# One stream of 128 scan steps in place of a loop over eight chunks, in a state-space scan on all engines

## The chip, the core and the metric

The kernel runs on one core of a Trainium2 chip. The metric is device time in microseconds (us) of one execution of the whole program, as the median of several runs. Engines are named as the profile names them: PE is TensorE (matmuls) and PEld its weight loads, DVE is VectorE, ACT is ScalarE, POOL is GpSimd, SP is SyncE.

## The reference, cut to what matters

The program is a graph network of four layers over 3327 nodes with 128 features. The change lies in the first layer, which ends in a selective state-space scan along the nodes. Cut to that scan:

```python
u   = silu(conv(x_part)); dt = softplus(...); B, C = ...        # L x 256, L x 256, L x 16, L x 16
dA  = exp(dt[:, :, None] * A[None])                             # L x 256 x 16
dBu = dt[:, :, None] * B[:, None, :] * u[:, :, None]
def step(hst, inp):
    dAt, dBut, Ct = inp
    hst = dAt * hst + dBut                                      # 256 x 16 state
    return (hst, hst @ Ct)
_, ys = lax.scan(step, zeros, (dA, dBu, C))
y = (ys + u * D_skip) * silu(z)
x = x + y @ w_out                                               # the layer's residual
```

The other layers (two graph convolutions, three attention heads, gated units, a top-p attention in two rounds) are not touched.

## The kernel before, in words

The stage is `mamba_scan` (L779 to L924). The 256 inner channels lie on 128 partitions in two halves `m`; the nodes lie along the free dimension, 3328 columns cut into `NCH` = 8 chunks of `CW` = 416. The state index n runs over `DS` = 16. A **step** is one (chunk, n): 128 steps in all. Buffers `b = n % 2` alternate, so two steps are in flight. In one step:

- PE spreads row n of B and row n of C over all partitions with two small bfloat16 matmuls (`spread_b` L803, `spread_c` L808) into the PSUM tiles `bb` and `cc`.
- ACT makes `dA` for both halves with two Exp (L864, L865), copies `cc` to `cs` (L868), and keeps the last column of the preceding step's H as the next chunk's starting state (`keep_last` L856, L859).
- DVE multiplies DTU by the spread B in place (`inputs` L879, L884) and runs two scans along the columns into H (`scans` L886, L894).
- POOL multiplies H by `cs` into HC (tile HT in the profile, L848).
- PE adds HC over the 16 steps of a chunk into the PSUM tile `y` with an identity matmul (L832, "the sums").

Once in a chunk follow `gate` (L896: DVE, L901 and L903, from `y` to `yz`), `project` (L813: PE, L816, from `yz` back into `y`) and `update` (L905: DVE, L908, adds it to XT). These stand in the next chunk's first steps: `gate(i-1)` after `inputs` of n = 1, `update(i-1)` after `scans` of n = 1, `project(i-1)` on PE after the spreads of n = 2.

The order is written out by hand on each engine, with semaphores between them. On PE a chunk (`chunk` L819) begins with the spreads of n = 0 and n = 1; then, for each n, come the spreads of n + 2 while n + 2 < 16, and the sums of n. So inside a chunk spreads run two steps ahead of the sums, and at its end the last two sums go without spreads.

PE and DVE write chunk 0 out with constants and run chunks 1 to 7 in a hardware loop (L835, L921). ACT and POOL loop over all eight (L853, L842). In a loop the values waited for are worked out in registers. Each semaphore is first raised by one (`opens` L124, L128) and each wait asks for one more. `signal` (L118) raises a semaphore and waits for it on the same engine. `apart` (L131) is a no-op between a wait and an instruction.

Of the kernel before, what the change touches and what calls it, by code (L numbers as in the profile page):

```python
# [15 lines left out]
ACT = mybir.ActivationFunctionType  # L16
ALU = mybir.AluOpType
AX = mybir.AxisListType.X
ds = bass.ds

N = 3327
P = 128
T = (N + P - 1) // P
NP = T * P
CW = 416
NCH = NP // CW
# [6 lines left out]
DS = 16  # L33
# [79 lines left out]
def loaded(u, rounds):  # L113

    return 16 * rounds + 1 + (16 if isinstance(u, int) and u == T - 1 else 0)


def signal(eng, op, sem, value):  # L118

    op.then_inc(sem, 1)  # L120
    eng.wait_ge(sem, value + 1)


def opens(eng, *sems):  # L124

    for s in sems:
        for one in s if isinstance(s, (list, tuple)) else (s,):
            eng.sem_inc(one, 1)  # L128


def apart(eng):  # L131

    eng.nop(nofuse=True)
# [10 lines left out]
@contextmanager  # L144
def stage(nc, name):

    with ExitStack() as ctx:
        st = Stage(nc, name, ctx)  # L150
        with nc.Block() as st.block:
            yield st
        HELD.extend(st.all)
        if len(HELD) > MOST_HELD:
            clear(nc, HELD)
# [623 lines left out]
def mamba_scan(nc, k):  # L779

    with stage(nc, "scan") as st:
        dA, H = (st.sb(w, [P, 2, 2, CW]) for w in ("dA", "H"))
        last = st.sb("last", [P, DS, 2])

        HC = k.HT[:, 0:4 * CW].rearrange("p (a b c) -> p a b c", a=2, b=2)
        yz = k.HT[:, 4 * CW:6 * CW].rearrange("p (b c) -> p b c", b=2)
        bb, cc = st.ps("bb", [P, 2, 2, BANK]), st.ps("cc", [P, 2, BANK])  # L790
        y = st.ps("y", [P, 2, BANK])
        s_bb, s_cc, s_dA, s_scan, s_dB, s_hc, s_y = (st.sems(w, 2) for w in ("bb", "cc", "dA", "scan", "dB", "hc", "y"))
        s_last, s_cs = st.sems("last", 2), st.sems("cs", 2)
        cs = st.sb("cs", [P, 2, CW])
        s_yz, s_wo, s_xt, s_own = st.sem("yz"), st.sem("wo"), st.sem("xt"), st.sem("own")
        HALF = DS // 2
        skip = VCOL["L0_gnn_D_skip"]

        @st.block.tensor
        def _(pe):  # L800
            opens(pe, s_bb, s_cc, s_y, s_wo)

            def spread_b(i, n):  # L803
                b, u = n % 2, i * HALF + n // 2
                pe.wait_ge(s_scan[b], 2 * u + 1)
                pe.matmul(bb[:, b, 1, :CW], k.sel[:, n, :], k.BC[:, ds(i * CW, CW)], start=True, stop=True).then_inc(s_bb[b], 1)

            def spread_c(i, n):  # L808
                b, u = n % 2, i * HALF + n // 2
                pe.wait_ge(s_cs[b], u + 1)  # L810
                pe.matmul(cc[:, b, :CW], k.sel[:, DS + n, :], k.BC[:, ds(i * CW, CW)], start=True, stop=True).then_inc(s_cc[b], 1)

            def project(i):  # L813
                pe.wait_ge(s_yz, i + 2)
                for m in range(2):
                    op = pe.matmul(y[:, 0, :CW], k.wout[:, m, :], yz[:, m, :], start=m == 0, stop=m == 1)  # L816
                op.then_inc(s_wo, 1)

            def chunk(i, first):  # L819
                for n in range(2):  # L820
                    spread_b(i, n)
                    spread_c(i, n)
                for n in range(DS):
                    if n + 2 < DS:
                        spread_b(i, n + 2)
                        spread_c(i, n + 2)
                    if n == 0 and not first:
                        project(i - 1)
                        pe.wait_ge(s_xt, i + 1)
                    pe.wait_ge(s_hc[n % 2], i * HALF + n // 2 + 2)  # L830
                    for m in range(2):
                        op = pe.matmul(y[:, m, :CW], k.ident[:], HC[:, n % 2, m, :], start=n == 0, stop=n == DS - 1)  # L832
                    op.then_inc(s_y[n % 2], 1)
            chunk(0, True)
            with pe.Fori(1, NCH) as i:  # L835
                chunk(i, False)
            project(NCH - 1)

        @st.block.gpsimd
        def _(g):  # L840
            opens(g, s_hc)
            with g.Fori(0, NCH) as i:  # L842
                for n in range(DS):
                    b, u = n % 2, i * HALF + n // 2
                    g.wait_ge(s_scan[b], 2 * u + 3)
                    g.wait_ge(s_cs[b], u + 2)
                    g.wait_ge(s_y[b], u + 1)
                    g.tensor_tensor(HC[:, b], H[:, b], cs[:, b:b + 1, :].to_broadcast([P, 2, CW]), ALU.mult).then_inc(s_hc[b], 1)  # L848

        @st.block.scalar  # L850
        def _(a):
            opens(a, s_dA, s_last, s_cs)
            with a.Fori(0, NCH) as i:  # L853
                cols = ds(i * CW, CW)

                def keep_last(n):  # L856
                    b, u = n % 2, i * HALF + n // 2
                    a.wait_ge(s_scan[b], 2 * u + 3)
                    signal(a, a.activation(last[:, n, :], H[:, b, :, CW - 1], ACT.Copy), s_last[b], u + 1)  # L859
                for n in range(DS):  # L860
                    b, u = n % 2, i * HALF + n // 2
                    a.wait_ge(s_scan[b], 2 * u + 1)
                    apart(a)
                    a.activation(dA[:, b, 0, :], k.DT[:, 0, cols], ACT.Exp, scale=k.alog[:, 0, n:n + 1]).then_inc(s_dA[b], 1)  # L864
                    a.activation(dA[:, b, 1, :], k.DT[:, 1, cols], ACT.Exp, scale=k.alog[:, 1, n:n + 1]).then_inc(s_dA[b], 1)  # L865
                    a.wait_ge(s_cc[b], u + 2)
                    a.wait_ge(s_hc[b], u + 1)
                    a.activation(cs[:, b, :], cc[:, b, :CW], ACT.Copy).then_inc(s_cs[b], 1)  # L868
                    if n:
                        keep_last(n - 1)  # L870
                keep_last(DS - 1)

        @st.block.vector
        def _(v):
            opens(v, s_dB, s_scan, s_yz, s_xt)
            own = Counter(v, s_own)
            own(v.memset(last[:], 0.0))

            def inputs(i, n):  # L879
                b, u = n % 2, i * HALF + n // 2  # L880
                v.wait_ge(s_bb[b], u + 2)
                v.wait_ge(s_scan[b], 2 * u + 1)
                apart(v)
                v.tensor_tensor(bb[:, b, :, :CW], k.DTU[:, :, ds(i * CW, CW)], bb[:, b, 1:2, :CW].to_broadcast([P, 2, CW]), ALU.mult).then_inc(s_dB[b], 1)  # L884

            def scans(i, n):  # L886
                b, u = n % 2, i * HALF + n // 2
                v.wait_ge(s_dB[b], u + 2)
                v.wait_ge(s_dA[b], 2 * (u + 1) + 1)
                v.wait_ge(s_hc[b], u + 1)  # L890
                v.wait_ge(s_last[b], u + 1)
                apart(v)
                for m in range(2):
                    v.tensor_tensor_scan(H[:, b, m, :], dA[:, b, m, :], bb[:, b, m, :CW], last[:, n, m:m + 1], ALU.mult, ALU.add).then_inc(s_scan[b], 1)  # L894

            def gate(i):  # L896
                cols = ds(i * CW, CW)
                for b in range(2):
                    v.wait_ge(s_y[b], (i + 1) * HALF + 1)
                for m in range(2):  # L900
                    own.start(v.scalar_tensor_tensor(yz[:, m, :], k.U[:, m, cols], k.vec[:, skip + m:skip + m + 1], y[:, m, :CW], ALU.mult, ALU.add))  # L901
                v.wait_ge(s_own, own.but())
                signal(v, v.tensor_tensor(yz, yz, k.ZS[:, :, cols], ALU.mult), s_yz, i + 1)  # L903

            def update(i):  # L905
                cols = ds(i * CW, CW)
                v.wait_ge(s_wo, i + 2)
                signal(v, v.tensor_tensor(k.XT[:, cols], k.XT[:, cols], y[:, 0, :CW], ALU.add), s_xt, i + 1)  # L908

            def chunk(i, first):  # L910
                inputs(i, 0)
                for n in range(DS):
                    scans(i, n)
                    if n == 1 and not first:
                        update(i - 1)
                    if n + 1 < DS:
                        inputs(i, n + 1)
                    if n == 0 and not first:
                        gate(i - 1)
            chunk(0, True)  # L920
            with own.loop(NCH - 1, 2) as i:  # L921
                chunk(i + 1, False)
            gate(NCH - 1)
            update(NCH - 1)  # L924


# [1089 lines left out]
```

## Time and profile before

| | |
|---|---|
| time, median of 3 runs | 4197.45 us (4194.86 to 4202.59) |
| the profiled execution's own time | 4194.63 us |
| its span in the profile | 4192.9 us, 53,989 instructions |
| mean granted TensorE clock over the span | 0.898 of 2.4 GHz |
| the scan stage in the span | from 464 us to 944 us |

The whole program takes its time on several engines in turn (PE 75% of the span, DVE 74%, ACT 50%, POOL 11%), so the share of the whole span says little about this stage. The stage is read from the windows view (busy time of each engine in a stretch), the waits (who waited for whom), the timeline (instructions in order of time, with the idle time ahead of each and what ended it) and the DMA view.

### The profile page before, as it was taken

The numbers are of one execution on the slowest core, as the hardware profiler recorded it, in microseconds if no ns is written. First come the engines' busy times: TensorE is split into PE (matmuls) and PEld (weight loads), VectorE is DVE, ScalarE is ACT, GpSimd is POOL, SyncE is SP. The second block draws the span as 40 slices with busy tenths as digits, with TensorE's granted clock in tenths as the row PEclk, the third lists the DMA queues.
The fourth block names the chain that finished last, engine by engine and source line by source line (L and its number), as shares of the span: only waits on it lengthen the run. The fifth ranks groups of instructions, "written<-read, shape, count | busy, mean of one in ns | idle before, by whom it ended". The sixth has DMA issues, their size and how long they took to land. (4 is left out here: it accounts for less than half of the span.)

```text
span 4192.9 us, 53989 instructions
## 1 busy us (share of the span) xinstructions
PE 3161.5 (75%) x18163; PEld 2528.1 (60%) x18163; DVE 3097.9 (74%) x5415; ACT 2100.9 (50%) x3636; POOL 441.2 (11%) x283
## 2 busy tenths in 40 slices
PE   5996566667979858889999768877677477777575
PEld 4982222226867638889999446666565366556464
DVE  4765888882134459978888579988884899999894
ACT  3556555542010036668788455555453455655452
POOL 2000355550000000000000001110110010110010
PEclk7997898898989979999999989999899689889798
DMA  4970000004534336678888011111110011111111
GB/s 162 411 311 0 0 0 0 0 0 185 238 130 163 131 130 229 241 268 286 297 299 275 17 49 66 66 66 66 50 66 33 33 66 50 50 66 50 49 50 33
DMA packets 54060, 490.78 MB, mean 117 GB/s; under 512 B 9736, under 2 KB 16654, under 8 KB 27566
## 3 DMA queue, kind: packets, MB, share of 16 engines
q1 hardware_dynamic: 47008, 442.71, 28.7%
q10 hardware_dynamic: 6800, 45.04, 2.7%
q8 instruction: 118, 1.93, 0.2%
q14 instruction: 134, 1.10, 0.1%
HBM read 416.08 MB, written 71.64 MB: 116 GB/s over the span
## 5 line engine op out<-in xcount | busy, mean ns | idle before, releaser
L1427 PE MATMUL topp_ps<-ident,topp_E 128*128 128x128 f32 x1352 | 230.1, 333 | 295.5 <-DVE topp_rm L1775 293.1
L1427 PEld LDWEIGHTS topp_ps<-ident,topp_E 128*128 128x128 f32 x1352 | 199.7, 175 | 321.7 <-DVE topp_rm L1775 295.8
L1303 ACT ACTIVATE heads_PT<-heads_ps 128x512 f32<-128x512 f32 (+1 forms) x546 | 309.7, 567 | 119.3 <-PE heads_ps L1317 105.0
L1503 ACT ACTIVATE topp_PT<-topp_ps 128x512 f32<-128x512 f32 (+1 forms) x364 | 206.4, 567 | 322.4 <-PE topp_ps L1427 315.1
L832 PE MATMUL scan_y<-HT,ident 128*128 128x416 f32 x512 | 226.5, 567 | 133.0 <-POOL HT L848 127.7
L848 POOL TENSOR_TENSOR HT<-scan_H,scan_cs 128x832 f32<-128x832 f32 x128 | 254.3, 1986 | 612.1 <-DVE scan_H L894 612.1
L1407 PE MATMUL topp_mix<-topp_AT,SWl 128*128 128x256 f32 x1352 | 316.0, 393 | 1.4 <-DMA topp_AT<-adjT 1.4
L1317 PE MATMUL heads_ps<-ident,heads_L 128*128 128x128 f32 x2028 | 249.8, 283 | 82.5 <-DVE heads_L L1265 81.5
L1326 PE MATMUL heads_acc<-SW,heads_PT 128*128 128x128 f32 x2704 | 310.5, 275 | 0.0
L1326 PEld LDWEIGHTS heads_acc<-SW,heads_PT 128*128 128x128 f32 x2704 | 306.2, 192 | 0.0
L1239 DVE CUSTOM_DVE_ANT_0 heads_L<-heads_M,EP 128x3328 f32<-128x3328 bf16 x78 | 282.7, 3625 | 30.5 <-DMA heads_M<-masks 17.3
L1407 PEld LDWEIGHTS topp_mix<-topp_AT,SWl 128*128 128x128 f32 x1352 | 268.9, 199 | 57.5 <-issue 18.1
L1317 PEld LDWEIGHTS heads_ps<-ident,heads_L 128*128 128x128 f32 x2028 | 233.1, 146 | 89.8 <-DVE heads_L L1265 89.5
L894 DVE TENSOR_TENSOR_SCAN scan_H<-scan_dA,scan_last,scan_bb 128x416 f32<-128x416 f32 x256 | 262.6, 1068 | 27.1 <-DVE scan_bb L884 16.8
L1638 DVE MAX8 topp_C<-OT 128x8 f32<-128x208 f32 x880 | 248.6, 360 | 5.7
L1488 ACT ACTIVATE topp_E<-topp_lg 128x416 f32<-128x416 f32 (+1 forms) x416 | 214.7, 516 | 71.4 <-PE topp_lg L1418 43.2
L1294 ACT ACTIVATE heads_L<-heads_L,heads_nml 128x3328 f32<-128x3328 f32 x78 | 239.5, 3071 | 2.5
L832 PEld LDWEIGHTS scan_y<-HT,ident 128*128 128x128 f32 x512 | 93.9, 202 | 238.5 <-POOL HT L848 177.2
L1494 ACT ACTIVATE topp_E<-topp_E,topp_nmx 128x3327 f32<-128x3327 f32 x52 | 159.5, 3068 | 131.1 <-DVE topp_nmx L1570 130.8
L1772 DVE SCALAR_TENSOR_TENSOR topp_E<-topp_E,topp_thr 128x3327 f32<-128x3327 f32 x52 | 191.6, 3684 | 42.9 <-issue 25.9
L1603 DVE SCALAR_TENSOR_TENSOR topp_junk<-topp_E,topp_tau 128x2400 bf16<-128x2400 f32 x78 | 212.1, 2719 | 4.8 <-POOL topp_tau L1552 2.4
L1418 PE MATMUL topp_lg<-F,QT 128*128 128x416 f32 x416 | 161.2, 537 | 60.4 <-ACT topp_E L1488 58.8
(391 smaller groups left out, 6482.5 us busy)
## 6 DMA issues: line engine op xcount, KB each, us to landing
topp_AT<-adjT SPq DMA_DIRECT2D x52, 1664.0 KB, 6.5
heads_row<-in_adj SPq DMA_DIRECT2D x27, 1663.5 KB, 8.1
adjT<-gcn_AT ACTq DMA_DIRECT2D x13, 3328.0 KB, 16.4
gcn_AT<-adjT SPq DMA_DIRECT2D x13, 3328.0 KB, 10.5
gat_AT<-adjT SPq DMA_DIRECT2D x13, 3328.0 KB, 10.5
heads_M<-masks SPq DMA_DIRECT2D x52, 832.0 KB, 6.4
gcn_row<-in_adj SPq DMA_DIRECT2D x25, 1663.5 KB, 13.6
XT<-in_adj SPq DMA_DIRECT2D x24, 1663.5 KB, 7.9
```

The lines of the kernel that those rows point to most:

```text
L832: op = pe.matmul(y[:, m, :CW], k.ident[:], HC[:, n % 2, m, :], start=n == 0, stop=n == DS - 1)
L848: g.tensor_tensor(HC[:, b], H[:, b], cs[:, b:b + 1, :].to_broadcast([P, 2, CW]), ALU.mult).then_inc(s_hc[b], 1)
L894: v.tensor_tensor_scan(H[:, b, m, :], dA[:, b, m, :], bb[:, b, m, :CW], last[:, n, m:m + 1], ALU.mult, ALU.add).then_inc(s_scan[b], 1)
L1239: own(v.tensor_tensor_reduce(out=L[:, b, :], in0=M[:, m, :], in1=k.EP[h % 2][:], scale=1.0, scalar=-3e38, op0=ALU.add, op1=ALU.max, accum_ ...
L1294: signal(a, a.activation(L[:, b, :], L[:, b, :], ACT.Exp, bias=nml[:, b:b + 1], accum_out=rs[:, b:b + 1]), s_P, w + 1)
L1303: signal(a, a.activation(PT[:, 4 * g:4 * g + n, :], ps[:, g, 0:n * P].rearrange("p (t w) -> p t w", w=P), ACT.Copy), s_ev, 7 * w + g + 1)
L1317: op = pe.transpose(ps[:, g, q * P:(q + 1) * P], L[:, b, j * P:(j + 1) * P], k.ident[:])
L1326: op = pe.matmul(acc[:, 0], PT[:, j, :], SW[h % 2][:, j, :], start=j == 0, stop=j == T - 1)
L1407: op = pe.matmul(mix[:, 0:PW], XF[:, half * HALF + j, :], AT[:, j, :], start=half + j == 0, stop=False)
L1427: op = pe.transpose(ps[:, g % 3, r * P:(r + 1) * P], E[:, b, q, j * P:(j + 1) * P], k.ident[:])
L1488: signal(a, a.activation(E[:, b, q, j * CW:j * CW + n], lg[:, (NCH * q + j) % 3, :n], ACT.Copy, accum_out=part[:, b, q, j:j + 1]), s_z, NC ...
L1638: done.start(v.max(parts[:, s, :], W[:, s * SW:(s + 1) * SW]))
```

## The change

The loops are gone on all engines. The steps are numbered w = 0 to 127 (`ALL`), with chunk w // 16 and n = w % 16, and are written out with constants. `opens` and the plus ones fall away; waits for zero are left out at the first use of a buffer. On PE the spreads of step w + 2 come ahead of the sums of step w throughout, so that the spreads of a chunk's first two steps come ahead of the last two sums of the chunk before. On ACT `keep_last` of a chunk's last step comes after the three activations of the next chunk's first step, and no longer waits for itself; ACT waits for all of them at the very end. The order on DVE and POOL is unchanged. `signal_at` is `signal` without the plus one. The core of the diff:

```diff
+def signal_at(eng, op, sem, value):
+
+    op.then_inc(sem, 1)
+    eng.wait_ge(sem, value)
...
         s_last, s_cs = st.sems("last", 2), st.sems("cs", 2)
         cs = st.sb("cs", [P, 2, CW])
         s_yz, s_wo, s_xt, s_own = st.sem("yz"), st.sem("wo"), st.sem("xt"), st.sem("own")
-        HALF = DS // 2
+        ALL = NCH * DS
         skip = VCOL["L0_gnn_D_skip"]
+
+        def chunk_of(w):
+            return slice(w // DS * CW, (w // DS + 1) * CW)
 
         @st.block.tensor
         def _(pe):
-            opens(pe, s_bb, s_cc, s_y, s_wo)
-
-            def spread_b(i, n):
-                b, u = n % 2, i * HALF + n // 2
-                pe.wait_ge(s_scan[b], 2 * u + 1)
-                pe.matmul(bb[:, b, 1, :CW], k.sel[:, n, :], k.BC[:, ds(i * CW, CW)], start=True, stop=True).then_inc(s_bb[b], 1)
-
-            def spread_c(i, n):
-                b, u = n % 2, i * HALF + n // 2
-                pe.wait_ge(s_cs[b], u + 1)
-                pe.matmul(cc[:, b, :CW], k.sel[:, DS + n, :], k.BC[:, ds(i * CW, CW)], start=True, stop=True).then_inc(s_cc[b], 1)
+            def spreads(w):
+                b, u, n = w % 2, w // 2, w % DS
+                if u:
+                    pe.wait_ge(s_scan[b], 2 * u)
+                pe.matmul(bb[:, b, 1, :CW], k.sel[:, n, :], k.BC[:, chunk_of(w)], start=True, stop=True).then_inc(s_bb[b], 1)
+                if u:
+                    pe.wait_ge(s_cs[b], u)
+                pe.matmul(cc[:, b, :CW], k.sel[:, DS + n, :], k.BC[:, chunk_of(w)], start=True, stop=True).then_inc(s_cc[b], 1)
 
             def project(i):
-                pe.wait_ge(s_yz, i + 2)
+                pe.wait_ge(s_yz, i + 1)
                 for m in range(2):
                     op = pe.matmul(y[:, 0, :CW], k.wout[:, m, :], yz[:, m, :], start=m == 0, stop=m == 1)
                 op.then_inc(s_wo, 1)
-
-            def chunk(i, first):
-                for n in range(2):
-                    spread_b(i, n)
-                    spread_c(i, n)
-                for n in range(DS):
-                    if n + 2 < DS:
-                        spread_b(i, n + 2)
-                        spread_c(i, n + 2)
-                    if n == 0 and not first:
-                        project(i - 1)
-                        pe.wait_ge(s_xt, i + 1)
-                    pe.wait_ge(s_hc[n % 2], i * HALF + n // 2 + 2)
-                    for m in range(2):
-                        op = pe.matmul(y[:, m, :CW], k.ident[:], HC[:, n % 2, m, :], start=n == 0, stop=n == DS - 1)
-                    op.then_inc(s_y[n % 2], 1)
-            chunk(0, True)
-            with pe.Fori(1, NCH) as i:
-                chunk(i, False)
+                pe.wait_ge(s_xt, i + 1)
+
+            spreads(0)
+            spreads(1)
+            for w in range(ALL):
+                n = w % DS
+                if w + 2 < ALL:
+                    spreads(w + 2)
+                if n == 0 and w:
+                    project(w // DS - 1)
+                pe.wait_ge(s_hc[w % 2], w // 2 + 1)
+                for m in range(2):
+                    op = pe.matmul(y[:, m, :CW], k.ident[:], HC[:, w % 2, m, :], start=n == 0, stop=n == DS - 1)
+                op.then_inc(s_y[w % 2], 1)
             project(NCH - 1)
 
         @st.block.gpsimd
         def _(g):
-            opens(g, s_hc)
-            with g.Fori(0, NCH) as i:
-                for n in range(DS):
-                    b, u = n % 2, i * HALF + n // 2
-                    g.wait_ge(s_scan[b], 2 * u + 3)
-                    g.wait_ge(s_cs[b], u + 2)
-                    g.wait_ge(s_y[b], u + 1)
-                    g.tensor_tensor(HC[:, b], H[:, b], cs[:, b:b + 1, :].to_broadcast([P, 2, CW]), ALU.mult).then_inc(s_hc[b], 1)
+            for w in range(ALL):
+                b, u = w % 2, w // 2
+                g.wait_ge(s_scan[b], 2 * u + 2)
+                g.wait_ge(s_cs[b], u + 1)
+                if u:
+                    g.wait_ge(s_y[b], u)
+                g.tensor_tensor(HC[:, b], H[:, b], cs[:, b:b + 1, :].to_broadcast([P, 2, CW]), ALU.mult).then_inc(s_hc[b], 1)
 
         @st.block.scalar
         def _(a):
-            opens(a, s_dA, s_last, s_cs)
-            with a.Fori(0, NCH) as i:
-                cols = ds(i * CW, CW)
-
-                def keep_last(n):
-                    b, u = n % 2, i * HALF + n // 2
-                    a.wait_ge(s_scan[b], 2 * u + 3)
-                    signal(a, a.activation(last[:, n, :], H[:, b, :, CW - 1], ACT.Copy), s_last[b], u + 1)
-                for n in range(DS):
-                    b, u = n % 2, i * HALF + n // 2
-                    a.wait_ge(s_scan[b], 2 * u + 1)
+            def keep_last(w):
+                b = w % 2
+                a.wait_ge(s_scan[b], 2 * (w // 2) + 2)
+                a.activation(last[:, w % DS, :], H[:, b, :, CW - 1], ACT.Copy).then_inc(s_last[b], 1)
+
+            for w in range(ALL):
+                b, u, n = w % 2, w // 2, w % DS
+                if u:
+                    a.wait_ge(s_scan[b], 2 * u)
                     apart(a)
-                    a.activation(dA[:, b, 0, :], k.DT[:, 0, cols], ACT.Exp, scale=k.alog[:, 0, n:n + 1]).then_inc(s_dA[b], 1)
-                    a.activation(dA[:, b, 1, :], k.DT[:, 1, cols], ACT.Exp, scale=k.alog[:, 1, n:n + 1]).then_inc(s_dA[b], 1)
-                    a.wait_ge(s_cc[b], u + 2)
-                    a.wait_ge(s_hc[b], u + 1)
-                    a.activation(cs[:, b, :], cc[:, b, :CW], ACT.Copy).then_inc(s_cs[b], 1)
-                    if n:
-                        keep_last(n - 1)
-                keep_last(DS - 1)
+                for m in range(2):
+                    a.activation(dA[:, b, m, :], k.DT[:, m, chunk_of(w)], ACT.Exp, scale=k.alog[:, m, n:n + 1]).then_inc(s_dA[b], 1)
+                a.wait_ge(s_cc[b], u + 1)
+                if u:
+                    a.wait_ge(s_hc[b], u)
+                a.activation(cs[:, b, :], cc[:, b, :CW], ACT.Copy).then_inc(s_cs[b], 1)
+                if w:
+                    keep_last(w - 1)
+            keep_last(ALL - 1)
+            for b in range(2):
+                a.wait_ge(s_last[b], ALL // 2)
 
         @st.block.vector
         def _(v):
-            opens(v, s_dB, s_scan, s_yz, s_xt)
             own = Counter(v, s_own)
             own(v.memset(last[:], 0.0))
 
-            def inputs(i, n):
-                b, u = n % 2, i * HALF + n // 2
-                v.wait_ge(s_bb[b], u + 2)
-                v.wait_ge(s_scan[b], 2 * u + 1)
+            def inputs(w):
+                b, u = w % 2, w // 2
+                v.wait_ge(s_bb[b], u + 1)
+                if u:
+                    v.wait_ge(s_scan[b], 2 * u)
                 apart(v)
-                v.tensor_tensor(bb[:, b, :, :CW], k.DTU[:, :, ds(i * CW, CW)], bb[:, b, 1:2, :CW].to_broadcast([P, 2, CW]), ALU.mult).then_inc(s_dB[b], 1)
-
-            def scans(i, n):
-                b, u = n % 2, i * HALF + n // 2
-                v.wait_ge(s_dB[b], u + 2)
-                v.wait_ge(s_dA[b], 2 * (u + 1) + 1)
-                v.wait_ge(s_hc[b], u + 1)
-                v.wait_ge(s_last[b], u + 1)
+                v.tensor_tensor(bb[:, b, :, :CW], k.DTU[:, :, chunk_of(w)], bb[:, b, 1:2, :CW].to_broadcast([P, 2, CW]), ALU.mult).then_inc(s_dB[b], 1)
+
+            def scans(w):
+                b, u, n = w % 2, w // 2, w % DS
+                v.wait_ge(s_dB[b], u + 1)
+                v.wait_ge(s_dA[b], 2 * (u + 1))
+                if u:
+                    v.wait_ge(s_hc[b], u)
+                    v.wait_ge(s_last[b], u)
                 apart(v)
                 for m in range(2):
                     v.tensor_tensor_scan(H[:, b, m, :], dA[:, b, m, :], bb[:, b, m, :CW], last[:, n, m:m + 1], ALU.mult, ALU.add).then_inc(s_scan[b], 1)
 
             def gate(i):
-                cols = ds(i * CW, CW)
+                cols = slice(i * CW, (i + 1) * CW)
                 for b in range(2):
-                    v.wait_ge(s_y[b], (i + 1) * HALF + 1)
+                    v.wait_ge(s_y[b], (i + 1) * DS // 2)
                 for m in range(2):
                     own.start(v.scalar_tensor_tensor(yz[:, m, :], k.U[:, m, cols], k.vec[:, skip + m:skip + m + 1], y[:, m, :CW], ALU.mult, ALU.add))
                 v.wait_ge(s_own, own.but())
-                signal(v, v.tensor_tensor(yz, yz, k.ZS[:, :, cols], ALU.mult), s_yz, i + 1)
+                signal_at(v, v.tensor_tensor(yz, yz, k.ZS[:, :, cols], ALU.mult), s_yz, i + 1)
 
             def update(i):
-                cols = ds(i * CW, CW)
-                v.wait_ge(s_wo, i + 2)
-                signal(v, v.tensor_tensor(k.XT[:, cols], k.XT[:, cols], y[:, 0, :CW], ALU.add), s_xt, i + 1)
-
-            def chunk(i, first):
-                inputs(i, 0)
-                for n in range(DS):
-                    scans(i, n)
-                    if n == 1 and not first:
-                        update(i - 1)
-                    if n + 1 < DS:
-                        inputs(i, n + 1)
-                    if n == 0 and not first:
-                        gate(i - 1)
-            chunk(0, True)
-            with own.loop(NCH - 1, 2) as i:
-                chunk(i + 1, False)
+                cols = slice(i * CW, (i + 1) * CW)
+                v.wait_ge(s_wo, i + 1)
+                signal_at(v, v.tensor_tensor(k.XT[:, cols], k.XT[:, cols], y[:, 0, :CW], ALU.add), s_xt, i + 1)
+
+            inputs(0)
+            for w in range(ALL):
+                i, n = divmod(w, DS)
+                scans(w)
+                if n == 1 and i:
+                    update(i - 1)
+                if w + 1 < ALL:
+                    inputs(w + 1)
+                if n == 0 and i:
+                    gate(i - 1)
             gate(NCH - 1)
             update(NCH - 1)
```

## Rows read from the trace of the kernel before

**Rows 1.** Windows view, chunk 2: busy us (instructions) by engine, PEclk is the granted clock.

```profile
581.46:641.41 59.95, 37.37 (x100) 16.12 (x100) 50.65 (x52) 31.29 (x66) 31.81 (x16) 0.91 0.00 0
```

**Rows 2.** Waits of DVE, scan stage, then whole span: us in total, times, longest us.

```profile
DVE scan_bb L884 <- PE scan_bb L806: 30.6, 8, 4.3
DVE scan_H L894 <- DVE scan_bb L884: 16.8, 56, 0.3
DVE XT L908 <- PE scan_y L816: 9.7, 8, 1.8
...
DVE topp_E L1772 <- issue: 25.9, 9, 4.1
```

**Rows 3.** Timeline from chunk 1 into 2: start, us, engine, line, xcount [idle before <-releaser].

```profile
573.85 2.05 DVE L894 TENSOR_TENSOR_SCAN scan_H<-scan_dA,scan_last,scan_bb 128x416 f32<-128x416 f32 x2
...
576.86 1.28 ACT L864 ACT_TABLE_LOAD   x1 [0.66 <-ACT scan_last L859]
577.97 1.66 PE L832 MATMUL scan_y<-HT,ident 128*128 128x416 f32 x4 [1.26 <-POOL HT L848]
...
580.12 1.03 DVE L884 TENSOR_TENSOR scan_bb<-DTU,scan_bb 128x832 f32<-128x832 f32 x1 [4.22 <-PE scan_bb L806]
```

**Rows 4.** Timeline of chunk 2's first steps, DVE and PE.

```profile
581.46 2.05 DVE L894 TENSOR_TENSOR_SCAN scan_H<-scan_dA,scan_last,scan_bb 128x416 f32<-128x416 f32 x2 [0.32 <-DVE scan_bb L884]
...
583.57 0.35 PE L806 MATMUL scan_bb<-BC,sel 96*128 x1 [3.23 <-DVE scan_H L894]
...
584.35 1.20 DVE L901 SCALAR_TENSOR_TENSOR HT<-U,vec,scan_y 128x416 f32<-128x416 f32 x2
...
586.76 3.14 PE L816 MATMUL scan_y<-HT,wout 128*128 128x416 f32 x4 [2.66 <-DVE HT L903]
586.84 2.05 DVE L894 TENSOR_TENSOR_SCAN scan_H<-scan_dA,scan_last,scan_bb 128x416 f32<-128x416 f32 x2
...
590.02 0.59 DVE L908 TENSOR_TENSOR XT<-XT,scan_y 128x416 f32 x1 [1.14 <-PE scan_y L816]
...
592.17 2.05 DVE L894 TENSOR_TENSOR_SCAN scan_H<-scan_dA,scan_last,scan_bb 128x416 f32<-128x416 f32 x2 [0.30 <-DVE scan_bb L884]
```

**Rows 5.** Timeline of DVE, steps of chunk 2, then of chunk 0.

```profile
595.46 2.05 DVE L894 TENSOR_TENSOR_SCAN scan_H<-scan_dA,scan_last,scan_bb 128x416 f32<-128x416 f32 x2
...
598.73 2.05 DVE L894 TENSOR_TENSOR_SCAN scan_H<-scan_dA,scan_last,scan_bb 128x416 f32<-128x416 f32 x2 [0.30 <-DVE scan_bb L884]
...
504.87 2.05 DVE L894 TENSOR_TENSOR_SCAN scan_H<-scan_dA,scan_last,scan_bb 128x416 f32<-128x416 f32 x2
...
507.98 2.05 DVE L894 TENSOR_TENSOR_SCAN scan_H<-scan_dA,scan_last,scan_bb 128x416 f32<-128x416 f32 x2
```

**Rows 6.** Timeline of the end of the stage, DVE and PE.

```profile
933.27 2.05 DVE L894 TENSOR_TENSOR_SCAN scan_H<-scan_dA,scan_last,scan_bb 128x416 f32<-128x416 f32 x2
...
939.22 1.21 DVE L901 SCALAR_TENSOR_TENSOR HT<-U,vec,scan_y 128x416 f32<-128x416 f32 x2 [3.89 <-PE scan_y L832]
...
941.54 1.66 PE L816 MATMUL scan_y<-HT,wout 128*128 128x416 f32 x4 [2.43 <-DVE HT L903]
...
943.31 0.59 DVE L908 TENSOR_TENSOR XT<-XT,scan_y 128x416 f32<-128x416 f32 x1 [1.83 <-PE scan_y L816]
```

**Rows 7.** Windows view of a chunk's first steps and of the end of the stage.

```profile
585.00:594.80 9.80, 7.27 (x11) 3.33 (x12) 7.80 (x9) 2.26 (x6) 3.16 (x3) 0.50 0.00 0
...
930.00:944.00 14.00, 6.78 (x17) 2.71 (x16) 7.84 (x9) 1.40 (x4) 5.00 (x3) 1.00 0.00 0
```

**Rows 8.** Line L128 (the body of `opens`) at the start of the stage.

```profile
L128 PEldq EVENT_SEMAPHORE  x7: 51/51/51, 464.1 to 465.0; - x7
```

**Rows 9.** DMA queues of instructions, whole span, then 522 to 942 us.

```profile
q8 instruction: 118, 1.93, 0.2%
q14 instruction: 134, 1.10, 0.1%
...
q14 instruction: 1, 0.01, 0.0%
```

## The prediction

> **What bounds the stage now.** I read the windows view first, one window to a chunk, to see which engine is full. In chunk 2 [rows 1] DVE is busy for 50.65 of 59.95 us, POOL for 31.81, PE for 37.37, ACT for 31.29; no data moves by DMA. DVE sets the pace, and what a chunk can lose is DVE's idle time. The waits of DVE come next [rows 2]: three groups hold nearly all of it. It waits for a spread of B eight times (30.6 us, up to 4.3 each), for its own `inputs` ahead of the scans 56 times (16.8 us, 0.3 each), and for `project` eight times (9.7 us). The timeline shows where each lies. (1) At a chunk's border [rows 3] the step that starts at 573.85 is followed by the next at 581.46, 7.61 us later: PE's last sums (577.97 plus 1.66 us) wait for POOL, the new chunk's spreads stand behind them, and DVE idles 4.22 us for the spread. (2) Inside a looped chunk, every second step takes 3.27 us from scan to scan (595.46 to 598.73), with 0.30 idle ahead of the next scan; in chunk 0, where DVE's waits are constants, a step takes 3.11 (504.87 to 507.98) [rows 5]. ACT and POOL loop in chunk 0 too, so the 0.16 us is DVE's own: the 56 waits are eight in each of the seven looped chunks, where the value waited for changes. (3) In the second step of a chunk `update` waits 1.14 us for `project`, which takes 3.14 us [rows 4]; at the end of the stage the same matmuls take 1.66 [rows 6]. The granted clock is 0.50 (1.2 GHz) in the first stretch and 1.00 (2.4 GHz) in the second [rows 7].
>
> **The border.** The spreads of the next chunk's first two steps move ahead of the last two sum pairs on PE; no DMA moves with them, and nothing in the stage issues one. The first waits for the scans of n = 14 alone, which end a whole step before DVE wants it, as inside a chunk, and what it waits for besides, ACT's copy of n = 14, comes before that step's end there too. So the border step should take 3.11 in place of 7.61: 4.50 times 7 borders is **31.5 us** (that they are alike is in rows 2: 7 times 4.22 of the 30.6, and the eighth wait is the stage's first). What they are moved past: the sums behind them wait for POOL, which starts on H after the same scan that the spread waits for and needs some 2 us, so the spreads (0.35 us each [rows 4]) lie in that time and delay nothing. `keep_last` of n = 15 moves behind three activations on ACT; what it keeps is read only a chunk later, and the semaphore of its buffer is asked for two steps later, as inside a chunk: nothing.
>
> **The waits as constants.** Of the eight slow steps in each looped chunk, six lie outside (1) and (3): 6 times 7 times 0.16 is **6.7 us**. That POOL and ACT lose register work too is worth nothing, since neither is full [rows 1].
>
> **The first two steps.** From 581.46 to 586.84 (5.38) they hold `gate`, busy throughout, and stay. From 586.84 to 592.17 (5.33) there are 0.16 of registers and the 1.14 of waiting; the next step, to 595.46, has 0.18 over 3.11, a spread that comes late behind sums at the low clock [rows 4, 5]. Whether these go hangs on the clock. Before the slow `project` PE stood idle 3.23 us, did spreads of well under 1 us, and stood idle 2.66 more [rows 4]; before the fast one it did sums, stood idle 2.43, and kept 2.4 GHz [rows 6, 7]. After the change the first gap is gone, since sums go on through the border. From rows 6, DVE's last scans start at 933.27 and `gate` can start 5.95 us later; counted from n = 15's scans, DVE would reach `gate` after one step and from scan to gate as now (584.35 less 581.46): 3.11 plus 2.89, or 6.00 us. So the sums are done just when DVE comes, and `project` follows 2.41 us after `gate` starts (584.35 to 586.76). With two spreads in between PE idles some 2 us, under the 2.43 that kept the clock. At 2.4 GHz `project` delivers after 1.77 us (941.54 to 943.31), so 4.18 after `gate` starts. DVE, with 2.49 to its next scans (584.35 to 586.84) and 2.05 of them, comes at 4.54: no wait. I take the row that is nearest, the end of the stage. The gain is then 0.16 plus 1.14 plus 0.18, 1.48 times 7: 10.4 us; at 1.2 GHz everywhere it is 0.16 times 7, or 1.1. As the gap is close to one that kept the clock, and PE does less before `project` than in the middle of a chunk, I count two chunks of seven as still slow: 10.4 less 2 times 1.32 is **7.7 us**.
>
> **The start.** PE's seven increments in `opens` run from 464.1 to 465.0 [rows 8], then comes the first spread; without them it can come up to 0.9 us earlier. ACT's and DVE's own go too. Bounds 0 and 0.9; I take **0.8**, since all engines start together.
>
> **The tables.** ACT loads its table once a chunk, at the loop's head (1.28 us [rows 3]); without a loop one load should be left and seven go. I price that at nothing: the load at 576.86 ends at 578.14, and DVE's idle time ends on the spread at 580.12, not on ACT [rows 3]; the border has already been counted. The Trainium skill, "ScalarE: Activation LUTs", section "What ACT_TABLE_LOAD costs", puts a switch at about 1.28 us of load and 1.38 of drain; seven at 2.66 would take a further 18.6 us off, some 4132. The load agrees with this trace, and the row on the spread is why I don't add it.
>
> **Code.** Straight code has to be fetched as it goes, loops did not: one packet came from 522 to 942 us [rows 9]. Over the whole span 53,989 instructions took 252 packets, 214 each. A chunk runs 334 busy instructions (100, 100, 52, 66 and 16 in rows 1), the stage 2,700, and I estimate that waits double that: some 5,000, so about 23 packets in 430 us, one in 19 us, where the whole kernel takes one in 17. I price them at zero: DVE and PE are written out in chunk 0 already, and a step there takes its 3.11 us. The upper bound is rival 4.
>
> **The sum.** 31.5 + 6.7 + 7.7 + 0.8 = 46.7 us. The profiled execution took 4194.63 us, so it becomes 4147.9. The median of the runs is 2.8 higher, 4197.45; against it the forecast is **4150 us**. The bounds of the sum: the clock kept at all starts and 0.9 at the start gives 49.5, lost at all and nothing at the start 39.3.
>
> **The rivals.**
> 1. The low clock stays at every chunk's start: 40.1 us with 0.8 at the start, so 4157. For it: PE idles 2 us before and about 1 after `project`, at each chunk. Against it: rows 6. Chance 0.25.
> 2. `gate` waits for the last sums. Now they are long done when DVE comes; then they end within 0.05 us of it (6.00 against 5.95). If they ran at 1.2 GHz, 3.14 for 1.66, that is 1.4 us at 7 starts, 10 us less gain: 4160. Against it: sums inside a chunk run at 2.4 GHz. Chance 0.10.
> 3. A wait for a constant costs DVE as much as the registers did: 6.7 us and 7 times 0.16 are not gained, 4158. Against it: chunk 0's 3.11. Chance 0.05.
> 4. Slower than before: fetches stall DVE. Each of some 23 would have to hold it for over 2 us to eat the gain. The longest stop of DVE that the profile puts down to issue alone is 4.1 us [rows 2]; at that price they cost 94 us, 4150 plus 94, 4244. It decides if a block comes only when the one before is used up. Chance 0.03.
> 5. The seven table loads do stand on the path, beside the border: 7 times 1.28, 9 us more, 4141. Against it: the order of ends in rows 3. Chance 0.03.
> 6. The spreads, though ahead in the list, still come late, as they wait for something that the last sums release; the border stays and only 6.7 and 0.8 are gained: 4190, within 0.2%. Against it: inside a chunk the same order runs without a wait. Chance 0.02.
>
> **The numbers.** The forecast has the rest, 0.52. A measurement of this kernel can tell about 0.2% (8 us) from no change. Cases 1, 2, 3, 5 and the forecast are faster by more, 0.95; case 6 is the same, 0.02; case 4 is slower, 0.03. The range goes from 4140 (all of the 49.5 and a little, or case 5) to 4164 (case 1 or 2 and a run that lies some us high, as the three runs of before differ by 8): it leaves out cases 4 and 6 and the ends of others.
>
> **What would show it.** Scan starts 3.11 us apart through each border, and DVE's group of waits for the spread of B down from 30.6 to about 1 us; no 0.30 ahead of every second scan; `project` at 1.66 us and no wait at `update` where PEclk stays 1.00, 3.14 and 1.1 where it falls; `gate` starting 6.0 us after the scans of n = 15 start; one table load; a chunk of about 53 us with DVE busy for 95% of it; some twenty packets of instructions and no DVE idle time at them. A border step over 4 us, or steps over 3.2 us in mid-chunk, would make the forecast wrong.

## The result and the profile after

The median goes from 4197.36 us (4194.86 to 4202.59, 4 runs) to **4133.45 us** (4132.31 to 4134.51, 4 runs): a ratio of 0.9847 [0.9835, 0.9859], faster by 63.9 us. The forecast was 4150 with a range down to 4140, so the gain is larger than any of its cases had it. The profiled execution of after took 4134.51 us (span 4132.5, 53,241 instructions, mean granted clock 0.903), 60.1 less than that of before.

First the stage. DVE's timeline of after, through the border from chunk 0 to chunk 1 (answers to [rows 3, 4]), and the stage's last instruction ([rows 6]):

```profile
514.99 2.05 DVE L897 TENSOR_TENSOR_SCAN scan_H<-scan_dA,scan_last,scan_bb 128x416 f32<-128x416 f32 x2
516.96 1.01 DVE L886 TENSOR_TENSOR scan_bb<-DTU,scan_bb 128x832 f32<-128x832 f32 x1
518.10 2.05 DVE L897 TENSOR_TENSOR_SCAN scan_H<-scan_dA,scan_last,scan_bb 128x416 f32<-128x416 f32 x2
...
520.98 1.20 DVE L904 SCALAR_TENSOR_TENSOR HT<-U,vec,scan_y 128x416 f32<-128x416 f32 x2
...
523.37 2.05 DVE L897 TENSOR_TENSOR_SCAN scan_H<-scan_dA,scan_last,scan_bb 128x416 f32<-128x416 f32 x2
525.67 0.59 DVE L911 TENSOR_TENSOR XT<-XT,scan_y 128x416 f32<-128x416 f32 x1 [0.26 <-PE scan_y L823]
...
527.56 2.05 DVE L897 TENSOR_TENSOR_SCAN scan_H<-scan_dA,scan_last,scan_bb 128x416 f32<-128x416 f32 x2
...
898.23 0.59 DVE L911 TENSOR_TENSOR XT<-XT,scan_y 128x416 f32<-128x416 f32 x1 [2.72 <-PE scan_y L823]
```

The border step, 514.99 to 518.10, takes 3.11 us in place of 7.61, with no idle time ahead of the new chunk's `inputs`. `gate` starts 5.99 us after the scans of n = 15 did. The last `update` ends at 898.82, before it was 943.90: 45.1 us earlier, although the stage before this one ended 1.4 us later than in the other execution (462.72 for 461.33, the end of DVE's L781, L775 before). From there to the end the stage went from 482.6 to 436.1 us: **46.5 us less**.

DVE's waits of after, in the stage and, the last three, at one line far behind it (answers to [rows 2]):

```profile
DVE XT L911 <- PE scan_y L823: 4.6, 5, 2.7
DVE scan_bb L886 <- PE scan_bb L815: 1.5, 4, 0.5
DVE scan_H L897 <- DVE scan_bb L886: 0.5, 1, 0.5
...
DVE topp_E L1772 <- DVE topp_some L1783: 20.6, 21, 1.0
DVE topp_E L1772 <- issue: 5.9, 4, 1.8
DVE topp_E L1772 <- DVE topp_thr L1769: 0.4, 1, 0.4
```

The wait for the spread of B fell from 30.6 to 1.5 us, the 56 waits of 0.3 us ahead of the scans are one, and `project` costs 4.6 instead of 9.7. The windows view by chunk ([rows 1]; PEclk is the granted clock), two chunks and three short stretches:

```profile
518.10:571.51 53.41, 36.38 (x100) 15.95 (x100) 50.53 (x52) 28.47 (x65) 31.53 (x17) 0.94 0.00 0
571.51:624.14 52.63, 33.79 (x100) 14.65 (x100) 50.32 (x53) 28.63 (x65) 31.58 (x17) 1.00 0.00 1
...
524.00:528.00 4.00, 3.32 (x6) 1.26 (x5) 3.48 (x5) 1.27 (x3) 1.98 (x1) 0.52 0.00 0
...
896.00:900.00 4.00, 2.75 (x5) 1.03 (x4) 0.59 (x1) 0.00 (x0) 0.00 (x0) 0.52 0.00 0
577.00:582.00 5.00, 4.00 (x13) 1.88 (x13) 4.73 (x6) 1.79 (x4) 1.99 (x1) 1.00 0.02 3
```

A chunk takes 52.6 us where the clock stays at 2.4 GHz and up to 54.0 where it falls to 1.2 for some us (near 524, 630, 740 and 790, and at the very end); from 577 to 582, at the border of a chunk of 52.6, it is at 1.00. DVE is busy for 93 to 96% of a chunk.

So 46.5 of the 60.1 us are the stage. The rest came from a place that the diff doesn't touch. In the last stage, top-p attention, DVE looks at a flag (`some`, L1783), and jumps over a block that is rarely needed to `masked` (L1772). One such jump on DVE's timeline, before (idle time and what ended it in brackets; "issue" is a wait that the profile gives no cause for):

```profile
2760.03 0.15 DVE L1783 TENSOR_SCALAR topp_some<-topp_acc 1x1 int32<-1x1 f32 x1
2764.26 3.68 DVE L1772 SCALAR_TENSOR_TENSOR topp_E<-topp_E,topp_thr 128x3327 f32<-128x3327 f32 x1 [4.08 <-issue]
```

and the same round after:

```profile
2716.45 0.15 DVE L1783 TENSOR_SCALAR topp_some<-topp_acc 1x1 int32<-1x1 f32 x1
2717.57 3.68 DVE L1772 SCALAR_TENSOR_TENSOR topp_E<-topp_E,topp_thr 128x3327 f32<-128x3327 f32 x1 [0.97 <-DVE topp_some L1783]
```

The instructions are the same, and DVE waits for no other engine; before, the jump was 3.1 us late. Before, six of 23 such jumps were 2.2 to 3.1 us late, after none (in the other three of the 26 rounds the block is run). The idle time ahead of L1772 over all rounds is 25.9 + 15.6 + 0.4 = 41.9 us before (the first of these is the last line of [rows 2]) and 20.6 + 5.9 + 0.4 = 26.9 after: **15.0 us**. With the 1.4 us of the earlier stages, 46.5 and 15.0 come to all of the 60.1: 46.5 + 15.0 − 1.4 = 60.1. (The median fell by 3.8 more: before's profiled execution lies just under its runs, after's at the top of its own.)

### The profile page after: what moved, and what is told of

Its sections match the earlier page's. It is cut to its first block and busy times, and to the rows that moved or that the text cites. A ratio compares the mean times of both kernels' runs of the same rounds, so it can differ in the third digit from the quotient of the medians.

```text
span 4132.5 us, 53241 instructions
## 1 busy us (share of the span) xinstructions
PE 3146.7 (76%) x18163; PEld 2519.0 (61%) x18163; DVE 3096.7 (75%) x5415; ACT 2081.6 (50%) x3629; POOL 439.7 (11%) x283
## 3 DMA queue, kind: packets, MB, share of 16 engines
q8 instruction: 123, 2.02, 0.2%
q14 instruction: 145, 1.19, 0.1%
## 5 line engine op out<-in xcount | busy, mean ns | idle before, releaser
L1488 ACT ACTIVATE topp_E<-topp_lg 128x416 f32<-128x416 f32 (+1 forms) x416 | 214.9, 517 | 70.7 <-PE topp_lg L1418 42.7
L1772 DVE SCALAR_TENSOR_TENSOR topp_E<-topp_E,topp_thr 128x3327 f32<-128x3327 f32 x52 | 191.6, 3684 | 27.8 <-DVE topp_some L1783 20.6
```

The source lines that it names most:

```text
L1488: signal(a, a.activation(E[:, b, q, j * CW:j * CW + n], lg[:, (NCH * q + j) % 3, :n], ACT.Copy, accum_out=part[:, b, q, j:j + 1]), s_z, NC ...
```

## The experiments

Theory A: it is the place of DVE's later code that makes those jumps fast or slow. The scan's code on DVE, written out, makes what lies behind it 582 instructions further on (counted in the compiled programs), and nothing else in the change matters to them. The rival: something that the changed stage does or leaves behind makes them fast. The second question was which part of the change carries the border. Every kernel is compared with the kernel before, run beside it on the same chip.

**1. Before, with 70 idle increments on DVE** (582 = 4 × 128 + 70), in a stage ahead of the scan:

```diff
             over_odd(v, NPC, body, own, 2)
+            for _ in range(70):
+                v.sem_inc(s_own, 1)
```

> The kernel before, its loops kept, with 70 semaphore increments more on DVE at the end of the first adjacency stage, where DVE stands idle for 16 us. The change made DVE's code 582 instructions longer, and 582 is 70 more than a multiple of 128 and of 256. Theory A, the place of the code: the last 15 us of the gain come from where DVE's later code lies, so six jumps at L1772 (2.5 to 3.6 us each) shrink to 0.5 us, top-p takes 15 us less, and the whole about 4182 us. Theory B, the moment: those jumps are slow because of what else runs at that time, and the change only moved them in time: nothing moves here, 4197 us. Theory C, loops: the fetcher was upset by the loops of the scan: 4197 us too. The scan stage stays as it was in all of them (border steps 7.6 us).

Measured: 4189.37 us (11 runs) beside 4199.75, ratio 0.9977 [0.9968, 0.9986]. Its waits at the same line (two further down here):

```profile
DVE topp_E L1774 <- DVE topp_some L1785: 20.6, 21, 1.0
...
DVE topp_E L1774 <- issue: 5.9, 4, 1.8
...
DVE topp_E L1774 <- DVE topp_thr L1771: 0.4, 1, 0.4
```

These are after's numbers to the tenth, in a kernel that has the old scan, whose border steps still take 7.6 us. So 70 instructions that do nothing bring the 15.0 us at this line. The whole gained 10, where 15 had been expected. Its profile reaches the top-p stage 5.3 us later than that of before, by the increments and the spread between executions together, and one stop inside the rarely needed block got longer by 3.0 us, in this kernel alone. Before, then here:

```profile
DVE topp_one L1757 <- remote: 2.3, 1, 2.3
...
DVE topp_one L1759 <- remote: 5.3, 1, 5.3
```

Theory A stands, but a shift that frees one line can hold DVE up at another.

**2 and 3. After, with 93 increments at each of two places** (DVE's code then lies 768 further on than before, 6 × 128) **and with 58 at the first place alone** (640, 5 × 128). The edit of the former:

```diff
             over_odd(v, NPC, body, own, 2)
+            for _ in range(93):
+                v.sem_inc(s_own, 1)
...
             over_odd(v, NPC, body, own, per)
+            for _ in range(93 if name == "gcn1" else 0):
+                v.sem_inc(s_own, 1)
```

> The changed kernel with 186 increments more on DVE (93 at the end of the first adjacency stage, 93 at the end of the second pass, both where DVE stands idle), so that its later code lies 768 instructions behind that of the kernel before, a multiple of 128 and of 256. Theory A: the six slow jumps of the kernel before come back at the same rounds, top-p takes 15 us more, and the whole about 4148 us. Theories B and C: the jumps stay at 0.5 us and the whole at 4133 to 4136 us.

> The changed kernel with 58 increments more on DVE in the first idle time alone: its later code then lies 640 instructions behind that of the kernel before, a multiple of 128 but not of 256. Theory A with a step of 128 instructions (one packet of 8 KB): the six jumps are slow again at the same rounds, top-p 15 us longer than in the changed kernel. Theory A with a step of 256: they don't come back at those rounds. Theory that 186 mattered by the time it took and not by the place: fewer or none come back, as this takes a third of it.

Measured: 4166.09 us (ratio 0.9925 [0.9912, 0.9939]) and 4159.39 (0.9904 [0.9889, 0.9919]). The waits of the kernel with 58:

```profile
DVE topp_E L1774 <- issue: 28.8, 11, 4.3
...
DVE topp_E L1774 <- DVE topp_some L1785: 13.8, 14, 1.0
...
DVE topp_E L1774 <- DVE topp_thr L1771: 0.4, 1, 0.4
```

43.0 us are idle ahead of that line, 42.5 in the kernel with 186, and in both the late jumps are those of before, in the same six rounds. So shifts by whole multiples of 128 leave the pattern as it was (640 and 768 behave as 0), while 70 and 582, which is 70 more than such a multiple, leave no late jump at this line. The whole times are higher than the jumps explain. Of the 23.3 us between the spans of the kernel with 58 (4157.3) and of the plain one beside it (4134.0, experiment 5), 16.1 are at this line and the rest is not traced; in the kernel with 186 the second increments, expected to lie in idle time, lay on the path ahead of the attention stage: DVE's first instruction behind them starts after 11.1 us of idle time, 1.5 in experiment 5.

**4. Before, with 43 increments**, a shift that is no multiple of 128 and isn't 70 either; the edit is that of experiment 1.

> The kernel before with 43 increments more on DVE in the first idle time. If the slow jumps return when the code has moved on by a third of 128 instructions (in the second top-p stage every third round is slow, so a round moves it by a third or two thirds), 43 more puts them at other rounds of the second stage, about as many (3 to 5), and in the first stage at other rounds too; the scan stage stays. By the rival (the moment decides) the same rounds as before are slow. 4190 to 4200 us in both: the rounds in the trace tell them apart, not the time.

Measured: 4199.23 us, ratio 0.9997 [0.9987, 1.0006]. Waits of this kernel:

```profile
DVE topp_E L1774 <- issue: 26.6, 9, 4.9
...
DVE topp_E L1774 <- DVE topp_some L1785: 15.7, 16, 1.0
```

With the 0.4 of the third group that is 42.7 us, as before, but on the timeline the late jumps are now in six other rounds. The place of the code decides which jumps are late, and of the shifts tried only 70 and 582 make none late at this line.

**5. After once more**, beside experiments 3, 4 and 8, to see what differs between executions.

> The changed kernel itself once more, beside the others of this call. Expected 4131 to 4138 us, no jump at L1772 over 0.6 us, a scan stage 46 us shorter than before.

Measured: 4136.01 us, ratio 0.9851 [0.9837, 0.9864]; 26.9 us idle at L1772, the same groups as in after. `update` waits for `project` at the end alone, where in after it waits in four chunks too, and the stage takes 433.8 us from the earlier stage's end (436.1 in after): the clock fell at three borders, in after at four.

**6. The old order on PE, written out**: the straight stream, but a chunk's first two spreads behind the last sums.

```diff
-            spreads(0)
-            spreads(1)
             for w in range(ALL):
                 n = w % DS
-                if w + 2 < ALL:
+                if n == 0:
+                    spreads(w)
+                    spreads(w + 1)
+                if n + 2 < DS:
                     spreads(w + 2)
```

> The changed kernel with PE's order at the border as before: the first two spreads of a chunk behind the last two sums of the chunk before. Constants, straight code and the number of instructions stay. Theory (the sum of the prediction): the border step goes from 3.11 back to about 7.3 to 7.6 us at 7 borders, the project step loses its clock at each, and the whole is 31 to 38 us longer, 4165 to 4171 us. Rival: the border is hidden elsewhere and straight code is what counts: under 10 us longer.

Measured: 4176.57 us, ratio 0.9949 [0.9934, 0.9964], the stage 34.0 us longer than in after. The whole lies above what was expected: its profiled execution takes 39.9 us more than that of after, and the 5.9 us outside the stage are not explained. DVE's timeline at its first border:

```profile
513.32 2.05 DVE L898 TENSOR_TENSOR_SCAN scan_H<-scan_dA,scan_last,scan_bb 128x416 f32<-128x416 f32 x2
519.42 1.03 DVE L887 TENSOR_TENSOR scan_bb<-DTU,scan_bb 128x832 f32<-128x832 f32 x1 [4.05 <-PE scan_bb L815]
520.58 2.05 DVE L898 TENSOR_TENSOR_SCAN scan_H<-scan_dA,scan_last,scan_bb 128x416 f32<-128x416 f32 x2
```

The wait for the spread is back, and the border step takes 7.26 us; in the step after next `update` waits for `project` in every chunk (4.98 us or more, where after has 3.83 at best). Writing everything out without PE's order gives 0.35 us a border. The idle time at the jump stayed at 26.9 us, as theory A asks, DVE's code being the same.

**7. The new order on PE, in the loops**: before, with the spreads of the next chunk ahead of the last two sums, PE's last chunk written out for that, and all else as it was.

```diff
...
                     if n + 2 < DS:
                         spread_b(i, n + 2)
                         spread_c(i, n + 2)
+                    elif not final:
+                        spread_b(i + 1, n + 2 - DS)
+                        spread_c(i + 1, n + 2 - DS)
...
```

> The kernel before with its loops and register waits kept, and only PE's order changed: the spreads of the next chunk's first two steps come ahead of the last two sums (PE's last chunk is written out). Theory 1, as priced in the prediction (ACT's table load and its late keep_last cost nothing): border steps of 3.3 us, 7 times 4.3 or 30 us, 4167 us. Theory 2, ACT takes the place of PE at the border, since with a loop its keep_last of n = 15 (which waits for the scans) and a table load of 1.28 us stand ahead of the next Exp: the scans wait for dA, a border step of 5.5 to 6 us, gain 7 times 1.6 to 2.1, or 11 to 15 us, 4183 to 4186 us.

Measured: 4184.56 us, ratio 0.9966 [0.9955, 0.9977]; the stage is 14.0 us shorter than before, 42.2 us are idle at the jump. Its timeline from chunk 1 into chunk 2, ACT and DVE:

```profile
572.22 2.05 DVE L898 TENSOR_TENSOR_SCAN scan_H<-scan_dA,scan_last,scan_bb 128x416 f32<-128x416 f32 x2
574.19 1.01 DVE L888 TENSOR_TENSOR scan_bb<-DTU,scan_bb 128x832 f32<-128x832 f32 x1
574.37 0.20 ACT L863 ACTIVATE scan_last<-scan_H 128x2 f32<-128x2 f32 x1 [2.96 <-DVE scan_H L898]
...
575.23 1.28 ACT L868 ACT_TABLE_LOAD   x1 [0.66 <-ACT scan_last L863]
576.52 0.64 ACT L868 ACTIVATE scan_dA<-DT,alog 128x416 f32 x1
577.07 0.62 ACT L869 ACTIVATE scan_dA<-DT,alog 128x416 f32 x1
...
577.83 2.05 DVE L898 TENSOR_TENSOR_SCAN scan_H<-scan_dA,scan_last,scan_bb 128x416 f32<-128x416 f32 x2 [2.63 <-ACT scan_dA L869]
```

PE is in time: `inputs` runs at 574.19 with no wait. But now the scans wait 2.63 us for ACT, which at the end of a loop copies `last` after the scans of n = 15, waits for that copy (0.66), loads its table (1.28) and only then makes `dA`. The border step is 5.61 us. PE's order alone is worth 2.0 us a border, writing out alone 0.35, both together 4.50: the two waits lay beside each other, and the shorter one held the time as soon as the longer one was gone. The Trainium skill, "ScalarE: Activation LUTs", section "What ACT_TABLE_LOAD costs", gives the load 1.28 us, as this row shows; the 1.38 of drain that it adds for a switch to a different set doesn't stand behind this load, as the activation starts 0.01 us later.

**8. After, with ten small matmuls ahead of each `project`**, into columns of PSUM that nothing reads, to shorten PE's idle time while it waits for `gate`.

```diff
             def project(i):
+                pe.wait_ge(s_cs[1], min(DS // 2 * (i + 1) + 1, ALL // 2))
+                for _ in range(10):
+                    pe.matmul(cc[:, 1, CW:CW + 96], k.sel[:, 0, :], k.BC[:, 0:96], start=True, stop=True)
                 pe.wait_ge(s_yz, i + 1)
```

> The changed kernel with ten small matmuls (96 columns, into unused columns of cc) ahead of each project on PE, in its idle time of some 2 us, so that PE is not idle before it. It tests the term of the sum that hung on the clock: if the step after the border (3.83 to 5.20 us, most where the granted clock fell) is longer by the clock alone, it is 3.83 in all seven chunks and the step behind it 3.11, the last project takes 1.66, and the stage is 4 to 5 us shorter, 4128 to 4131 us. If project is late for another cause, the steps stay; if the small matmuls hold project up, they get longer.

Measured: 4133.21 us (4129.01 to 4135.88), ratio 0.9841 [0.9828, 0.9855], beside 4136.01 and 0.9851 for after: the intervals overlap. The same step at two chunks of this kernel, PE's timeline:

```profile
523.86 1.66 PE L826 MATMUL scan_y<-HT,wout 128*128 128x416 f32 x4 [1.69 <-DVE HT L909]
...
681.72 2.88 PE L826 MATMUL scan_y<-HT,wout 128*128 128x416 f32 x4 [1.71 <-DVE HT L909]
```

In the second the clock had fallen again: the windows view gives 0.50 from 684 to 688. It fell at three borders of seven. The work before both `project`s is the same, and PE idles as long (1.69 and 1.71 us), so what makes the clock fall stays open. The test is weak, too: the matmuls took only 0.4 us off the idle time, which is 2.14 us ahead of the first `project` of after.

## Why the prediction was wrong

Step by step, with what the stage of the profiled execution shows:

- **The border**, 31.5 us: 31.7. All seven border steps take 3.11 us. That it needed both PE's order and ACT's straight stream wasn't in the working: experiment 7 shows 14.0 for the first alone.
- **The waits as constants**, 6.7: 6.9. From n = 3 on no step inside a chunk takes over 3.12 us.
- **The first two steps**, 7.7: 7.5 at n = 1 and n = 2, and 0.65 more at n = 0 (5.27 for 5.37), from two errors that cancel, which is luck. Four chunks of seven were slow at n = 1 (4.19, 4.41, 5.20, 4.22 us), not two; with the step behind it each cost from 0.8 to 1.4 against a fast chunk, where 1.32 was counted; and where the clock stayed, the step takes 3.83 and not 4.03.
- **The start**, 0.8: 1.0. Not counted: the stage's last `project` now runs at 1.2 GHz (row at 898.23: a wait of 2.72, before 1.83), 0.9 lost, and one step of chunk 0 takes 3.50, 0.4 lost.
- **The tables**, nothing: no gain came of them beyond the border's, but the border's 31.7 needed ACT's load and its wait for the copy gone, as experiment 7 shows. The result lies near the 4132 that the prediction worked out from the Trainium skill's figure, but not for that reason: the stage gave its 46.5 us without it.
- **Code, priced at zero: this step failed.** In the stage it held: with 15 packets on q14 and 6 on q8 there (the two queues that carry instructions), DVE lost at most the 0.4 us of that one step. But the step looked for the cost of straight code only where that code stands, and only as a loss. The longer code moved all that DVE has behind it, and six late jumps in another stage went: 15.0 us gained, an accident of the code's length that 58 idle instructions take back. The row was in hand. [Rows 2] end with the 25.9 us at L1772 that no engine explains, nine waits, and the prediction took from it a price for rival 4 without asking what it was, or whether it would move. With 15.0 the sum is 61.7 us, 4194.63 less 61.7 is 4132.9, and 4134.51 was measured; the 1.4 us of the earlier stages are most of the rest.

Rivals 2, 3, 5 and 6 are out by the steps above. Rival 1's low clock came at four starts of seven and cost 0.8 to 1.4 us at each. Of rival 4, stops of DVE that no engine explains do exist, in another stage, and the change took them away.

The traces show what lies in the late time: a transfer of code. The DMA view of the two jumps in the section on the result, from the end of `some` to the start of `masked` (2760.18 to 2764.26 us before, then 2716.59 to 2717.57 after):

```profile
q1 hardware_dynamic: 80, 0.85, 49.7%
q14 instruction: 1, 0.01, 0.5%
...
q1 hardware_dynamic: 31, 0.41, 99.5%
```

Before, one packet of instructions comes on q14; after, none does. Five of the ten profiled executions (before, and experiments 2, 3, 4 and 7) have six late jumps each. In all 30 a packet of 8 KB on q14 starts during the idle time, 1.7 to 2.0 us before L1772 does; of the 200 jumps that are in time, in all ten, 3 have one. The view names no engine for a packet; that these are DVE's is read from the 30 against the 3. In the 5.3 us at L1759 of experiment 1 there are two.

The Trainium skill, "Runtime: NRT & Kernel Launch", section "Instruction fetch mechanics", says that code is fetched ahead in sequence, and that a taken branch to code not yet there has to wait for a fetch. The packets in the late jumps agree with it. Where it speaks of blocks of 16 KiB, or 256 instructions, the packets on q8 are 16 KB here (123 packets, 2.02 MB), but those on q14 are 8 KB (145 packets, 1.19 MB), and a shift by 640, which is no multiple of 256, gave the pattern of before; for these jumps the measurement decides. What stays open is which places are late: no run shows why shifts of 70 and 582 leave no late jump at L1772, and the shift modulo 128 is not the whole rule, as the long stop at L1759 came with 70 and not with 582.

## What to carry to other kernels

Wherever a change alters the length of an engine's code, look for idle time of that engine behind jumps, in every later stage, that the profile puts down to no engine (here to issue, at one line to remote), and see in the DMA view whether a packet of instructions lies in it; that time can be gained or lost, and no view of the changed stage shows it. Before a gain is put to a change's credit, shift the code of the kernel before by some idle instructions and see whether part of it comes without the change. When a wait is to be removed, look for the next one that ends inside it on another engine (here ACT's copies and table load), since the price of the first alone is only the time to the second.

## What the runs showed that was not expected

- Idle increments can make a kernel faster: 70 of them gave a ratio of 0.9977 [0.9968, 0.9986]. And they can take back a third of a gain: 58 in after moved the ratio from 0.9851 to 0.9904 (16.1 of the 23.3 us at L1772).
- A jump that is late costs DVE 2 to 4 us more than the 1.0 of idle time that it takes otherwise, and at L1772 the same jumps are late in each kernel with the same shift, modulo 128 instructions. A packet of instructions starts in each of the 30 late ones.
- With the same instructions ahead of it, `project` took 1.66 us in one chunk and 2.88 in another, where the clock had fallen (experiment 8). Which borders were hit also changed between two executions of after.
